# Gate bias added by VectorE in PSUM, and the negative branch of the leaky ReLU moved to ScalarE

### What is the reference?

```python
# layer 0, relation 1 only
h = relu(layernorm(x)) @ W_loop.T
g = h @ Wg_loop.T
vals = (h + b_loop) * sigmoid(g + bg_loop)
x = x + relu((adj.T == 1) @ vals)
# layer 1
f = relu(layernorm(x)) @ W_w.T + W_b
q = f @ Q_w.T + Q_b;  k = f @ K_w.T + K_b
e = q @ k.T / sqrt(128)
e = where(e >= 0, e, 0.2 * e)          # leaky ReLU
e = where(adj == 0, -1e9, e)
out = x + relu(softmax(e) @ f)
```

### What was edited?

The gate's bias is no longer a product: VectorE adds it to the gate half in place in PSUM (`bias_gates`), and `gate_tanh` waits for that. For the first group it adds both halves' biases (`bias_first_gates`). The bias rows come by DMA to all 128 partitions (`load_rows`), and the biases that are needed as columns come as columns (`load_columns`), so the small products that spread or turned them go, with the splitting of the gate's row. `steep_branch` moves from VectorE to ScalarE, per graph, as a ReLU with scale -0.8 and a bias per row; the row's bias is the negated one, so the ReLU takes the place of the maximum. Copies of folded weights are merged. The orders of all five queues are written anew (not shown but for the first lines), and the store of the last half goes out from ScalarE's queue.

```diff
         def gate_tanh(act, S, g, half=None):
-            act.wait_ge(S["hg_first" if first else "hg"], g + 1)
+            act.wait_ge(S["biased_first" if first else "biased"], g + 1)
...
+        def bias_first_gates(dve, S, half):
+            first = half == 0
+            two = slice(graphs_of(half)[0], graphs_of(half)[-1] + 1)
+            dve.wait_ge(S["hg_first" if first else "hg"], 1)
+            dve.wait_ge(rows_moved, 1)
+            nc.vector.tensor_tensor(hg_view[:, two, :], hg_view[:, two, :], each_graph(gate_rows, 2), ALU.add)\
+                .then_inc(S["biased_first" if first else "biased"], 1)
+
+        def bias_gates(dve, S, g):
+            dve.wait_ge(S["hg"], g + 1)
+            nc.vector.tensor_tensor(g_view[:, :, :], g_view[:, :, :], each_graph(gate_rows[:, D:2 * D]), ALU.add)\
+                .then_inc(S["biased"], 1)
...
         def gate_arguments(pe, S, g, vals=0, hwS=0, h_biased=0, tanh=0):
...
-            nc.tensor.matmul(g_view[:, :, :], spread[:, :], parts[:, D:2 * D].unsqueeze(1).to_broadcast([128, PER, D]),
-                             start=True, stop=False)
             for b in range(PER):
-                ins = nc.tensor.matmul(g_view[:, b, :], graph(h0T[g % 2], b), w_hg[:, D:2 * D], start=False, stop=b == PER - 1)
+                ins = nc.tensor.matmul(g_view[:, b, :], graph(h0T[g % 2], b), w_hg[:, D:2 * D], start=True, stop=True)
...
+        def steep_branch(act, S, g, half=None):
+            r = g % 2
+            act.wait_ge(S["hwS"], counted_to(g, half))
+            if g < LAST:
+                act.wait_ge(S["e_masked"], g + 1)
+            else:
+                act.wait_ge(S["scores"], counted_to(g, half))
+            wait(act, S["logits"], PER * g)
+            e = b_agg if half == 1 else b_e
+            for b in graphs_of(half):
+                ins = nc.scalar.activation(graph(steep, b), graph(e, b), ACT.Relu, scale=SLOPE - 1.0,
+                                           bias=hW[r][:, b, STEEP:STEEP + 1])
+            ins.then_inc(S["steep"], 1)
...
-        def steep_branch(dve, S, g):
-            dve.wait_ge(S["hwS"], g + 1)
-            dve.wait_ge(S["e_masked"], g + 1)
-            wait(dve, S["logits"], PER * g)
-            nc.vector.scalar_tensor_tensor(by_graph(steep), by_graph(b_e), SLOPE - 1.0,
-                                           hW[g % 2][:, :, STEEP:STEEP + 1].to_broadcast([128, PER, D]), ALU.mult, ALU.max)\
-                .then_inc(S["steep"], 1)
...
+        def load_rows(engine):
+            for k, name in enumerate(("L0_gnn_b_loop", "L0_gnn_bg_loop", "L1_gnn_W_b")):
+                row = t[name] if k < 2 else t[name].unsqueeze(0)
+                engine.dma_start(rows[:, k * D:(k + 1) * D], row.to_broadcast([128, D])).then_inc(rows_in, 16)
+        def load_columns(engine):
+            engine.dma_start(W_wb[:, D:D + 1], t["L1_gnn_W_b"].unsqueeze(1)).then_inc(column_in, 16)
+            engine.dma_start(W_wb[:, D + 1:D + 2], t["L1_gnn_Q_b"].unsqueeze(1)).then_inc(score_columns_in, 16)
+            engine.dma_start(W_wb[:, D + 2:D + 3], t["L1_gnn_K_b"].unsqueeze(1)).then_inc(score_columns_in, 16)
...
         def tensor_program(pe, S):
             turn_gate_weights(pe)
             keep_busy(2)
             turn_first(pe, S, 0, half=0)
             gate_product(pe)
             turn_score_weights(pe)
+            keep_busy(2)
             turn_first(pe, S, 0, half=1)
             pe.wait_ge(gates_folded, 3)
-            gates(pe, S, 0, half=0)
-            gates(pe, S, 0, half=1)
+            first_gates(pe, S, 0)
+            first_gates(pe, S, 1)
...
```

More of the change, by code:

```diff
@@ L34 @@
 HW_COLS = D + 2
-CONSTANTS = 9
+CONSTANTS = 7
 NAMES = (
@@ L142, in build @@
         W_wb = sb("W_wb", [128, D + 3])
[L143 to L149, removed]
+        WgT = sb("WgT", [128, 128])
+        QKT = sb("QKT", [128, 2 * D])
+        AC = sb("AC", [128, 2, D + 1])
+        A, C = AC[:, 0, 0:D], AC[:, 1, 0:D]
+        a_col, c_col = AC[:, 0, D:D + 1], AC[:, 1, D:D + 1]
         w_hg = sb("w_hg", [128, 2 * D])
@@ L153, in build @@
         v_bias = sb("v_bias", [128, 1])
[L154 to L157, removed]
+        rows = sb("rows", [128, 2 * D + HW_COLS])
+        gate_rows = rows[:, 0:2 * D]
+        hw_row = rows[:, 2 * D:2 * D + HW_COLS]
         over = sb("over", [128, GROUPS])
@@ L221, in build @@
         products_in = sem("products_in")
-        scores_in = sem("scores_in")
+        column_in = sem("column_in")
+        score_columns_in = sem("score_columns_in")
+        rows_moved = sem("rows_moved")
         turned = sem("turned")
@@ L565, in fold_gate_product, with fold_rows @@
             nc.scalar.activation(w_hg[:, D:2 * D], b_agg[:, 0:D], ACT.Copy).then_inc(gates_folded, 1)
+        def fold_rows(act):
+            act.wait_ge(rows_in, 48)
+            nc.scalar.activation(rows[:, 0:D], rows[:, 0:D], ACT.Copy, scale=0.5).then_inc(rows_moved, 1)
         def fold_queries_keys(act):
             act.wait_ge(score_products_done, 2)
[L569 to L573, removed]
+            act.wait_ge(score_columns_in, 32)
+            nc.scalar.activation(AC[:, :, 0:D], b_pv[:, 0:4 * D].rearrange("p (k d) -> p k d", k=2)[:, :, 0:D], ACT.Copy)
+            nc.scalar.activation(a_col, b_pv[:, D:D + 1], ACT.Identity, bias=W_wb[:, D + 1:D + 2])
+            nc.scalar.activation(c_col, b_pv[:, 3 * D:3 * D + 1], ACT.Identity, bias=W_wb[:, D + 2:D + 3])\
                 .then_inc(scores_folded, 1)
@@ L585, in scalar_program @@
         def scalar_program(act, S):
             fold_gate_weights(act)
+            relu_first(act, S, 0, half=0)
             fold_gate_product(act)
-            relu_first(act, S, 0, half=0)
+            fold_rows(act)
             relu_first(act, S, 0, half=1)
             one_hot(act, S, 0)
+            mask(act, S, 0)
+            one_hot(act, S, 1)
             gate_tanh(act, S, 0, half=0)
             gate_tanh(act, S, 0, half=1)
+            mask(act, S, 1)
             relu_first(act, S, 1)
@@ L594, in scalar_program @@
             fold_queries_keys(act)
-            one_hot(act, S, 1)
+            relu_first(act, S, 2)
             one_hot(act, S, 2)
             gate_tanh(act, S, 1)
-            relu_first(act, S, 2)
-            mask(act, S, 0)
             fold_scores(act)
+            relu_second(act, S, 0)
+            gate_tanh(act, S, 2)
             one_hot(act, S, 3)
-            mask(act, S, 1)
-            gate_tanh(act, S, 2)
-            relu_second(act, S, 0)
+            v_to_sbuf(act, S, 0)
             relu_first(act, S, 3)
+            steep_branch(act, S, 0)
@@ L606, in scalar_program @@
             one_hot(act, S, 4)
-            v_to_sbuf(act, S, 0)
-            gate_tanh(act, S, 3)
             relu_first(act, S, 4)
             relu_second(act, S, 1)
-            gate_tanh(act, S, 4)
+            gate_tanh(act, S, 3)
+            mask(act, S, 2)
             v_to_sbuf(act, S, 1)
+            one_hot(act, S, 5)
             exponentials(act, S, 0)
-            mask(act, S, 2)
-            pT_to_sbuf(act, S, 0)
             relu_second(act, S, 2)
             relu_first(act, S, 5)
+            gate_tanh(act, S, 4)
@@ L618, in scalar_program @@
+            pT_to_sbuf(act, S, 0)
+            steep_branch(act, S, 1)
             mask(act, S, 3)
+            v_to_sbuf(act, S, 2)
             exponentials(act, S, 1)
+            attention(act, S, 0)
             relu_second(act, S, 3)
-            v_to_sbuf(act, S, 2)
-            attention(act, S, 0)
+            relu_first(act, S, 6)
+            steep_branch(act, S, 2)
             gate_tanh(act, S, 5)
             pT_to_sbuf(act, S, 1)
-            one_hot(act, S, 5)
+            mask(act, S, 4)
@@ L626, in scalar_program @@
+            exponentials(act, S, 2)
+            v_to_sbuf(act, S, 3)
             one_hot(act, S, 6)
-            relu_first(act, S, 6)
             one_hot(act, S, 7)
-            v_to_sbuf(act, S, 3)
+            pT_to_sbuf(act, S, 2)
+            attention(act, S, 1)
+            gate_tanh(act, S, 6)
             relu_second(act, S, 4)
[L631 to L634, removed]
             relu_first(act, S, 7)
-            mask(act, S, 4)
+            steep_branch(act, S, 3)
@@ L637, in scalar_program @@
             mask(act, S, 5)
-            v_to_sbuf(act, S, 4)
+            attention(act, S, 2)
             exponentials(act, S, 3)
             relu_second(act, S, 5)
+            v_to_sbuf(act, S, 4)
+            one_hot(act, S, 8)
+            pT_to_sbuf(act, S, 3)
             gate_tanh(act, S, 7)
-            attention(act, S, 2)
-            pT_to_sbuf(act, S, 3)
             relu_first(act, S, 8)
-            one_hot(act, S, 8)
-            one_hot(act, S, 9)
+            mask(act, S, 6)
@@ L647, in scalar_program @@
+            steep_branch(act, S, 4)
             v_to_sbuf(act, S, 5)
             exponentials(act, S, 4)
+            one_hot(act, S, 9)
+            pT_to_sbuf(act, S, 4)
+            attention(act, S, 3)
```

(198 more changed lines are left out.)

357 lines of the change are left out of this document (149 added, 208 removed), and 1 row of the table NAMES.

### Where does the old version spend its time?

One profiled execution on the slowest core, in us unless ns is written; L12 is line 12 of the kernel. 1 busy time (PEld: TensorE's weight loads), 2 busy tenths in 40 slices (PEclk: granted clock), 3 DMA queues, 4 the chain that ended last, 5 costly groups with the idle time before them and its releaser, 6 DMA issues.

```text
span 145.4 us, 3735 instructions
## 1 busy us (share of the span) xinstructions
PE 134.4 (92%) x1045; PEld 120.6 (83%) x1045; DVE 122.2 (84%) x527; ACT 104.8 (72%) x286; POOL 113.0 (78%) x212
## 2 busy tenths in 40 slices
PE   7699969999999999999999999999999998999830
PEld 2379958989898989989898989898989896989620
DVE  0999988979998989899989999998789697898760
ACT  0556764475695987699789689885698958799910
POOL 8688799995969796999999896989698936763330
PEclk9999999999999999999999999999999999999997
DMA  3798270204220527040555500422002050023143
GB/s 88 214 297 216 77 198 21 72 2 144 77 74 0 144 78 215 0 128 24 144 146 149 147 0 0 137 82 77 0 5 71 3 147 5 0 72 108 51 119 94
DMA packets 26136, 13.17 MB, mean 91 GB/s; under 512 B 889, under 2 KB 26114, under 8 KB 26114
## 3 DMA queue, kind: packets, MB, share of 16 engines
q1 hardware_dynamic: 25830, 12.78, 30.7%
q10 hardware_dynamic: 284, 0.13, 0.3%
HBM read 8.72 MB, written 4.19 MB: 89 GB/s over the span
## 4 chain that ended last, share of the span: by engine, by line
PE 79%; POOL 5%; DVE 5%; issue 3%; DMA 2%; ACT 1%; POOLq 0%; DVEq 0%
PE b_agg L1191 9%; PE b_e L1222 9%; PE b_hg L1209 9%; PE b_turn L1113 9%; PE b_v L1200 9%; PE b_pv L1231 8%; PE b_hg L1168 8%; PE b_hg L1181 8%; PE b_v L1113 5%; DMA pool_of_tiles<-in_x 2%; PE b_hg L1178 2%; POOL pool_of_tiles L400 2%; POOL pool_of_tiles L416 1%; DVE bn L745 1%; PE b_hg L1154 1%
## 5 line engine op out<-in xcount | busy, mean ns | idle before, releaser
L745 DVE BATCH_NORM_STATS2 bn<-pool_of_tiles 128x6 f32<-128x128 f32 x128 | 27.6, 277 | 3.0 <-DMA pool_of_tiles<-in_x 2.6
L409 POOL TENSOR_SCALAR pool_of_tiles<-pool_of_tiles,neg_means,roots 128x128 f32<-128x128 f32 x60 | 28.1, 480 | 1.3
L400 POOL TENSOR_SCALAR pool_of_tiles<-pool_of_tiles,neg_means,roots 128x128 f32<-128x128 f32 x60 | 27.0, 463 | 0.5
L416 POOL TENSOR_TENSOR pool_of_tiles<-att,pool_of_tiles 128x512 f32<-128x512 f32 x15 | 19.0, 1273 | 6.6 <-ACT att L509 6.6
L379 POOL TENSOR_TENSOR roots<-variances,minus_half 128x8 f32<-128x8 f32 x13 | 21.3, 1641 | 0.0
L545 ACT ACTIVATE p<-logits,neg_max 128x128 f32<-128x128 f32 x64 | 20.5, 399 | 0.6 <-DVE neg_max L843 0.6
L1191 PEld LDWEIGHTS b_agg<-vals,onehot 128*128 128x128 f32 x128 | 15.9, 191 | 4.0 <-issue 3.8
L1231 PE MATMUL b_pv<-hW,pT 128*128 128x129 f32 x128 | 17.1, 276 | 1.0 <-ACT att L509 0.7
L509 ACT ACTIVATE att<-b_pv,rinv 128x128 f32<-128x128 f32 x60 | 17.1, 373 | 1.0 <-DVE rinv L865 1.0
L1191 PE MATMUL b_agg<-vals,onehot 128*128 128x128 f32 x128 | 17.1, 277 | 0.6 <-issue 0.6
L1209 PE MATMUL b_hg<-w_hw,pool_of_tiles 128*128 128x130 f32 x128 | 17.2, 276 | 0.0
(11 more groups left out here) (148 smaller groups left out, 273.8 us busy)
## 6 DMA issues: line engine op xcount, KB each, us to landing
adj<-in_adj SPq DMA_DIRECT2D x16, 256.0 KB, 2.9
pool_of_tiles<-in_x SPq DMA_DIRECT2D x15, 256.0 KB, 2.8
out<-pool_of_tiles SPq DMA_DIRECT2D x15, 256.0 KB, 2.3
out<-pool_of_tiles SPq DMA_DIRECT2D x2, 128.0 KB, 2.8
pool_of_tiles<-in_x ACTq DMA_DIRECT2D x1, 128.0 KB, 2.9
pool_of_tiles<-in_x SPq DMA_DIRECT2D x1, 128.0 KB, 2.6
W_loop<-in_L_gnn_W_loop SPq DMA_DIRECT2D x1, 64.0 KB, 2.1
Wg_loop<-in_L_gnn_Wg_loop SPq DMA_DIRECT2D x1, 64.0 KB, 2.0
```

What stands on the lines that cost most here:

```text
L400: ins = pool.tensor_scalar(graph(xn0[r], b), graph(x[g % X_RING], b), neg_means[m][:, 0, b:b + 1], rstd[0][m][:, b:b + 1], ALU.add, ALU.mult)
L409: ins = pool.tensor_scalar(graph(xn1[r], b), graph(x1[g % Y_RING], b), neg_means[r][:, 1, b:b + 1], rstd[1][r][:, b:b + 1], ALU.add, ALU.mult)
L745: ins = nc.vector.bn_stats(bn[k][r][:, b, :], graph(tile, b))
```

### What were the times without the change?

| what | value |
|---|---|
| median of 3 | 145.92 us (145.86 to 146.8) |
| profiled execution, its own time | 147.22 us |
| its span in the profile | 145.4 us |
| TensorE matmul busy | 134.4 us (92%) |
| VectorE busy | 122.2 us (84%) |
| GpSimd busy | 113.0 us (78%) |
| ScalarE busy | 104.8 us (72%) |
| TensorE in the chain that ended last | 79% of the span |

### What was predicted before the run?

TensorE was taken to bound the kernel from 22 to 121 us. The sum was 145.9 - 3.3 + 1.0 + 0.4 = 144.0 us, or 143.8 with some small waits gone; range 140.5 to 147.5.

### What happened to the run time?

Slower: a run takes 3.0% more time than it did.

The kernel became slower: 150.92 us (median of 4, 150.05 to 151.42) against 146.36 us before, a ratio of 1.0305 with a 95% interval from 1.0234 to 1.0376. The profiled execution took 151.23 us by its own time, and its span is 149.4 us (145.4 before).

A forecast was written before the change was run, and what follows sets the result against it.

The forecast's parts named there:

- the start was put down as even: At the kernel's start, fewer small products and two half additions on VectorE were said to cancel: no net time.
- The product taken away: On TensorE's path, removing the gate's bias product in 15 groups of graphs at 0.22 us each would save 3.3 us.
- The 1.0 us for a crowded ScalarE: In the middle, ScalarE would become the tight engine, at 24.9 of 25 us; 1.0 us given back for queueing.
- The end: In the last 24.4 us, three more branches on ScalarE and their handovers would cost about 0.4 us.
- The way to a loss that the prediction described: Full ScalarE delays products: 47 to 72 us stretch grows 3%, tail 2 us, about 148 us; chance of slower 0.19.

### Why was the prediction wrong?

The forecast was a gain to 143.8 us; measured was a loss of 3.05% (150.92 against 146.36 us).

**The main cause, and the step that failed: the start was put down as even.** The prediction said that at the start fewer small products and two half additions on VectorE cancel, so it put the start at nothing, and it did not price the loads of the biases. The change loads each of three bias rows to all 128 partitions, 64 KB instead of 1.5 KB or less, in the first microseconds, when the first inputs and all weights are on their way too. Weights that had landed 2.0 to 2.3 us after their issue took 2.9 to 5.8 us, and the first sum over neighbours started at 16.09 instead of 12.34 us. With these three loads made small (and the row biases left out) it started at 12.26 us, and the kernel took 1.006 times the time of before instead of 1.0305: 0.0245 x 147.15 = 3.6 us. Moving the rows behind the query and key weights in their queue gained nothing (1.035), since the wait went to an input instead. TensorE's first gate products also ran slowly, eight in 3.11 us instead of 1.72; how much of the 3.6 us goes through that was not settled (with more filling products, `keep_busy`, ahead of them the ratio was 1.0213, with an interval that overlaps that of the change, and they still took 2.62 us in its trace). The two additions for the first group are not half ones either: each covers 512 columns (value and gate half of two graphs) and takes 0.70 us.

By stretch, in the profiled executions: the start grew by 3.75 us (forecast: nothing), the way from the first to the last neighbour sum shrank by 0.62 (forecast: 3.3 off and 1.0 given back), and the end grew by 0.87 (forecast: 0.4).

**The product taken away: right in kind, and mostly lost elsewhere.** The prediction took 3.3 us off TensorE's path for the gate's bias products. Between the first and the last neighbour sum TensorE's busy time fell from 107.39 to 106.09 us, although the new order does one more turn (0.44 us) and one more weighted sum (0.89 us) in that stretch: 1.30 + 1.33 = 2.6 us less for like work. But its idle time there rose from 1.81 to 2.49 us, 2.11 of it before 30 us while the pipeline fills, and the work done earlier did not shorten the end.

**The 1.0 us for a crowded ScalarE: not there.** The prediction gave 1.0 us back because ScalarE, with the branch, would become the tight engine in the middle. Its load rose, though less than forecast (in the stretch from 47 to 72 us from 21.23 to 23.59 us, where about 24.9 was estimated), but TensorE did not wait for it: from 30 us to the last neighbour sum it was idle for 0.38 of 94.67 us. With three of four branches on ScalarE left out in groups 3 to 11, ScalarE had about 6 us less to do and the ratio was 1.0324, no better. The way to a loss that the prediction described, this crowding, was therefore the wrong one, though the loss came.

**The end: 0.4 us forecast, 0.87 measured, with 1.33 us less work of TensorE in it.** The prediction blamed three more branches on ScalarE. With the branch of the last three groups back on VectorE the time did not move (1.0304), but the stretch from the last neighbour sum to the end took 24.00 us there, where kernels with the changed end took 24.45 to 24.95 and the kernel before 23.86. So the branch may cost 0.45 to 0.95 us, from one execution each; the time of that run cannot show it, as its first sum came 0.53 us later (16.62). Beside that, the time from the scores of group 14 to those of group 15 grew from 4.31 to 7.12 us, and it stayed at 7.12 in that run; the scores of group 14, which came 1.62 us sooner after the last sum, make up for part of it. The trace puts TensorE's wait there on VectorE's queue, where the last norm and a flag now come late; that this order is the cause is read from the chain and was not tried.

So with the start mended the kernel is still not shown to be faster than before: the run with the three loads small stands at 1.006 (0.9994 to 1.0126). In its trace the way from the first to the last sum took 108.59 us instead of 109.20, and the end 24.95 instead of 23.86, which is more than was saved. A way to bring the bias rows that leaves the start free and keeps the biases was not tried.

### What carries over to other kernels?

A row that is loaded to all partitions is cheap in instructions but was not so here in the first microseconds, when everything waits for weights and inputs: price each load that a change adds there, by its KB and by who is behind it, and look at the landing times of its neighbours. A busy share of 97% is no bottleneck as long as the engine before it in the chain has no gap; ask the trace who waited, and only then give time back. When a change rewrites the order of all queues, the saving of one instruction is not a forecast for the ends of the pipeline.

### What was not expected of the hardware?

Three loads of one 512-byte row to 128 partitions brought the whole DMA traffic of the first 9 us from 184 down to 150 GB/s (117 to 154 in the other runs with these loads, 181 and 196 without), so they cost more than their 192 KB. Three loads of 128 pieces of 4 bytes each had no cost that could be measured: the ratios with and without them are 1.006 and 1.0027, with intervals that overlap. And a granted clock that reads 1.00 did not vouch for full pace at the start: the eight gate products took 3.11 us against 1.72 before, most of them 634 ns each instead of 379, in a stretch that reads 1.00. In the run with the branch of the last groups back on VectorE the same products took the same 634 ns where the column reads 0.50 (1.2 GHz), after TensorE had waited 2.33 us for a weight. That the clock was low in the first case too is read from these durations; why it was low is open, as products after a wait of 0.97 us earlier in that run were at full pace (a turn of a weight in 0.30 us, as before the change, where the changed kernel took 0.45).
